# Moving GpSimd's split of the last expert's weights behind the writing of the last gates

**Trace summary.** One profiled execution on the slowest core, in us unless ns is written; L12 is line 12 of the kernel. 1 busy time (PEld: TensorE's weight loads), 2 busy tenths in 40 slices (PEclk: granted clock), 3 DMA queues, 4 the chain that ended last, 5 costly groups with the idle time before them and its releaser, 6 DMA issues.

```text
span 206.2 us, 4440 instructions; the slowest of 8 cores (202.0 to 206.2 us)
## 1 busy us (share of the span) xinstructions
PE 196.9 (95%) x1484; PEld 157.9 (77%) x1484; DVE 152.9 (74%) x387; ACT 163.8 (79%) x398; POOL 128.8 (62%) x180
## 2 busy tenths in 40 slices
PE   6797999999999999999999999999998999998994
PEld 6795667677587687578687677877988999986894
DVE  1258899999777669887789775746799866789473
ACT  2048789989899679799677987986797999997880
POOL 2543344899998786799777997559278100699200
PEclk9999999999999999999999999999999999999999
DMA  4950049217433114433003021000000008600001
GB/s 90 292 161 0 0 116 245 52 24 184 109 103 97 46 55 106 102 103 102 2 2 103 0 67 40 2 0 5 0 0 0 5 3 166 244 0 0 2 3 51
DMA packets 14022, 13.83 MB, mean 67 GB/s; under 512 B 1576, under 2 KB 10920, under 8 KB 14000
## 3 DMA queue, kind: packets, MB, share of 16 engines
q1 hardware_dynamic: 13424, 13.35, 24.5%
q10 hardware_dynamic: 576, 0.20, 0.4%
HBM read 10.12 MB, written 0.28 MB: 50 GB/s over the span
## 4 chain that ended last, share of the span: by engine, by line
PE 69%; DVE 10%; DMA 8%; ACT 5%; POOL 2%; issue 2%; SPq 2%; DVEq 0%; ACTq 0%
PE bank_s L316 13%; PE bank_o L412 13%; PE bank_t L330 12%; PE bank_s L435 6%; PE bank_qkv L272 5%; DVE t_KL L713 4%; DMA t_PT<-gates 4%; PE bank_yu L367 4%; DMA t_wk<-wkT_dram 3%; PE bank_t L460 3%; PE bank_qkv L299 3%; PE bank_s L285 2%; PE bank_s L460 2%; POOL t_PT L1012 2%; DVE t_nmax L602 2%
## 5 line engine op out<-in xcount | busy, mean ns | idle before, releaser
L767 POOL TENSOR_SCALAR t_prob<-t_prob,t_rden 128x512 f32<-128x512 f32 x64 | 45.2, 709 | 23.7 <-DVE t_rden L615 22.1
L602 DVE TENSOR_REDUCE t_nmax<-bank_s 128x1 f32<-128x512 f32 x64 | 43.8, 685 | 11.2 <-PE bank_s L316 10.1
L500 ACT ACTIVATE t_prob<-bank_s,t_nmax 128x512 f32<-128x512 f32 x64 | 44.2, 690 | 6.2 <-DVE t_nmax L602 5.5
L515 ACT ACTIVATE t_PT<-bank_t 128x512 f32<-128x512 f32 x64 | 38.2, 598 | 9.3 <-PE bank_t L330 9.0
L330 PEld LDWEIGHTS bank_t<-t_ident,t_prob 128*128 128x128 f32 x256 | 30.9, 140 | 10.6 <-POOL t_prob L767 2.1
L330 PE MATMUL bank_t<-t_ident,t_prob 128*128 128x128 f32 x256 | 38.7, 274 | 0.0
L713 DVE TENSOR_TENSOR t_KL<-t_prob,t_KH 128x256 fp32r<-128x256 f32 (+1 forms) x54 | 29.2, 557 | 11.6 <-ACT t_KH L569 11.3
L316 PE MATMUL bank_s<-t_KH,t_Q 128*128 128x512 f32 x64 | 31.1, 487 | 1.3 <-DVE t_Q L577 0.9
L412 PE MATMUL bank_o<-t_PT,t_V 128*64 128x256 f32 x256 | 31.2, 385 | 0.0
L559 ACT ACTIVATE t_prob<-bank_s,t_b 128x256 f32<-128x256 f32 (+1 forms) x54 | 26.8, 495 | 5.3 <-PE bank_s L435 5.0
L316 PE MATMUL bank_s<-t_KL,t_Q 128*128 128x512 f32 x64 | 25.3, 396 | 0.0
(11 more groups left out here) (233 smaller groups left out, 448.5 us busy)
## 6 DMA issues: line engine op xcount, KB each, us to landing
t_raw<-w1r_dram SPq DMA_DIRECT2D x8, 256.0 KB, 2.8
t_raw<-w2r_dram SPq DMA_DIRECT2D x8, 256.0 KB, 3.7
t_PT<-gates SPq DMA_DIRECT2D x8, 256.0 KB, 6.4
t_KH<-t_KH SPq DMA_DIRECT2D x6, 256.0 KB, 3.1
t_KL<-t_KL SPq DMA_DIRECT2D x6, 256.0 KB, 4.0
t_wk<-wkT_dram SPq DMA_DIRECT2D x2, 256.0 KB, 7.0
t_wq<-wqT_dram SPq DMA_DIRECT2D x1, 512.0 KB, 8.3
t_wv<-wvT_dram SPq DMA_DIRECT2D x1, 512.0 KB, 9.1
```

The source lines that it names most:

```text
L500: act.activation(prob[:, r, :], bank_s[k % RING_S][:], ACT.Exp, bias=nmax[:, r:r + 1], accum_out=den[:, r:r + 1]).then_inc(exp_done, 1)
L515: act.activation(PT[:, g % GQ, :, i * P:(i + 1) * P], bank_t[kt % RING_T][:].rearrange("p (a q) -> p a q", a=IT), ACT.Copy).then_inc(t_out, 1)
L602: dve.tensor_reduce(nmax[:, r:r + 1], bank_s[k % RING_S][:], AX.X, ALU.max, negate=True).then_inc(max_done, 1)
L767: pool.tensor_scalar(prob[:, r, :], prob[:, r, :], rden[:, r:r + 1], 1.0, ALU.mult, ALU.mult).then_inc(p_scaled, 1)
```

**Timings so far.**

| what | value |
|---|---|
| time, median of 3 runs | 210.16 us (208.07 to 210.37) |
| profiled execution, its own time | 208.02 us |
| its span, slowest core (cores 202.0 to 206.2) | 206.2 us |
| busy PE / DVE / ACT / POOL | 95% / 74% / 79% / 62% of the span |
| granted clock of TensorE | 1.00 on all cores |
| gates written (last), VectorE | 164.07 us |
| last gates back from memory | 180.2 us |
| first use of expert 9's weights | about 193 us |

**Task.**

```python
def _experts_mlp(x, g, W1, b1, W2, b2):
    xn = _rmsnorm(x, g)
    h = jnp.einsum('btc,ech->bteh', xn, W1) + b1
    h = jax.nn.gelu(h, approximate=False)
    return jnp.einsum('bteh,ehc->btec', h, W2) + b2
...
    h_s = _experts_mlp(u, g_shared, W1_s, b1_s, W2_s, b2_s).sum(axis=-2)
    scores = jax.nn.sigmoid(u @ centroids)
    gpk, i_topk = jax.lax.top_k(scores, K)
    gk = gpk / scores.sum(axis=-1, keepdims=True)
    routed_all = _experts_mlp(u, g_routed, W1_r, b1_r, W2_r, b2_r)
    routed_topk = jnp.take_along_axis(routed_all, i_topk[..., None], axis=2)
    h_r = (gk[..., None] * routed_topk).sum(axis=-2)
    return u + h_s + h_r
...
h = _layernorm(x, axis=-1) * (1 + ca) + sa
x = x + ga * _L0_attn_ref(h, L0_attn_wq, L0_attn_wk, L0_attn_wv, L0_attn_wo)
h = _layernorm(x, axis=-1) * (1 + cb) + sb
x = x + gb * _L0_ffn_ref(h, ...)
```

**Patch.** Slots 82 and 84 to 87 no longer split anything. GpSimd makes the remaining five steps (45 to 49, all of expert 9) after its last slot, when VectorE has written the gates of all four token blocks, and before it waits for the gates that come back from memory.

```diff
-SPLIT_PLAN = ((9, 33), (34, 38), (39, 43), (44, 45), (46, 48), (49, 51), (52, 53), (54, 56), (68, 73), (82, 83), (84, 88))
+SPLIT_PLAN = ((9, 33), (34, 38), (39, 43), (44, 45), (46, 48), (49, 51), (52, 53), (54, 56), (68, 73))
...
             for k in range(LAST):
                 pool_slot(pool, k)
+            pool.wait_ge(gate_ready, QUADS)
+            for i in range(len(SPLIT_SLOTS), 5 * E):
+                split_step(pool, i)
             for s in range(1, SUMS):
                 if s % 4 == 1:
                     pool.wait_ge(gate_loaded[s // 4], 64)
```

**Effect.** Change in run time: -0.56%.

The changed kernel took 208.62 us (median of 22 runs) where the kernel before, run beside it, took 209.26 us. The ratio is 0.9944, with a 95% interval of 0.9917 to 0.9972: by it the change is about 1.2 us faster, with 0.6 to 1.7 us in the interval. A second set of runs gave 0.9955 (0.9919 to 0.9992).

What follows compares the result with a forecast made beforehand. The prediction took TensorE to set the pace, its stops mostly ended by VectorE's residual pass. Minus 0.54, plus about 0.8, minus about 0.4 made roughly minus 0.1 us against a 210.16 us median; it forecast 209.8 us, range 207.7 to 211.2.

Steps and rivals of the forecast that it cites:

- two of its terms: TensorE's stops leaving the old place, minus 0.54 us, and the stop at 188.87 shrinking, minus about 0.4 us.
- The step that was mis-sized: At the split's old place, 152.78 to 158.26: TensorE's stops of 0.21 and 0.33 us leave the path, 0.54 us.
- The step on the new stops: Behind the last gate, about 164.3 to 169.7: slower residual passes make new TensorE stops of 0.5 to 1.0 us.
- The step on the last stop: At 188.87, where the gates' way to memory and back ends: the 0.64 us stop may shrink by up to 0.5 us.
- The strongest way to a slower kernel: VectorE has no slack behind ScalarE's gate copy; all 2.8 us reach TensorE, about 212.4 us; over 1% slower given 0.10.

**Why the prediction was right, and which step of it missed.**

The forecast was no difference above 1% (209.8 us, 207.7 to 211.2). Measured was 208.62 us, 0.56% faster with an interval of 0.28 to 0.83%. The overall reading held: one load is moved from one place to another, and what it costs is nearly the same at both. That the sum came near was in part luck, since two of its terms missed by 0.6 and 0.4 us in opposite directions, and the granted clock was not in it.

**The main cause.** The time moved so little because the same sharing costs nearly as much at either place. GpSimd's split lengthens VectorE's residual passes, which TensorE waits for. Taking it away before the routing won 1.17 us of TensorE's time, and putting it behind the last gate cost 0.94 us, so 0.23 us was left at the first expert sum, on every core. With the last expert not split at all, the lead at that sum was 1.23 us and the mean span of a core 0.85 us shorter than with the change. With the split done at both places, the sum came 1.08 us later than before, and the kernel took 1.0% longer. That is shown.

**What the rest of the gain is.** When both kernels were run again, the mean span of a core was 204.97 us before and 204.49 us with the change, 0.48 us less. Where the granted clock was the same (0.9860 before, 0.9863 on the 77 of 96 core records that fell with the change) the change took 0.28 us less, with a standard error of 0.16 us, which fits the 0.23 us. The other 0.2 us is that 19 of the 96 records kept the full clock and took 203.68 us, and none of the 240 of the kernel before did. Whether the 0.23 us reaches the end at full clock is not settled: in a later set, cores at 0.995 or more took 204.10 us with the change and 204.05 us before, uncertain by 0.3 us.

What stays open is why more cores keep their clock with the change: no trace of the kernel before with a fall near the end was taken, so the link between the moved stop and the clock is argued, not shown. It rests on an order in one set of runs. None of 96 core records kept the full clock without any split, 19 of 96 with the split behind the gates, and 45 of 96 with the split started after the first expert sum, where no lead at all was left at the second sum and the mean span was still 0.43 us shorter than before. In the traces, without any split the clock had begun to fall before 175 us on all eight cores; with the split behind the gates on four of eight (and on two more after 180 us), and in another trace on none by then; with the split still later on none before 180 us and on four after it.

**The step that was mis-sized.** The prediction took the cost of TensorE's stops from the idle time in brackets, 0.21 + 0.33 = 0.54 us. They cost 1.17 us, because a matmul's recorded 0.28 us covers the first 0.16 us of a gap between starts that are otherwise 0.12 us apart, and the next start behind each stop was also 0.1 us late. The start-to-start steps have the true cost. By the same error the gates were expected 0.5 us sooner and came 1.2 us sooner. The sum gave minus 0.1 us from 210.16 us, so about 210.1; no term gives the 209.8 us that was forecast.

**The step on the new stops held.** The stops that the split makes at its new place were put at 0.5 to 1.0 us and cost 0.94 us. The sharing comes some ten microseconds later than before (the split starts 20.0 us instead of 9.7 us after the start of the third token block's score on GpSimd), not eight as forecast. A still later place, behind the first sum, was no cheaper and took back the whole lead of 1.2 us.

**The step on the last stop missed.** The stop near the end was to shrink by up to 0.5 us since gates come sooner. It stayed: 0.26 to 1.27 us on the seven cores of the kernel before that have it (0.64 on the one that the forecast read), 0.59 to 1.28 us on the four cores of the changed kernel that have it. Sooner gates make GpSimd add the experts' sums sooner, beside residual passes with two inputs in SBUF. The pass ahead of the fourth sum took over 1.1 us (up to 1.79, alone 0.69) on 13 of 24 cores with the change and on 4 of 24 before. In the mean of the full-clock cores the fourth sum started 0.2 us later, which is less than its spread of 0.4 us from core to core.

**The strongest way to a slower kernel**, in which all of the 2.8 us that VectorE's passes were to lose reach TensorE, did not come: the passes beside the split lost 2.2 us, and 0.94 us of it reached TensorE. It did come, in another form, when GpSimd did not wait for the gates: three routing steps of 64 elements took 1.25, 0.65 and 1.32 us instead of 0.21 to 0.23, TensorE stopped for 2.59 us in one piece, on six of eight cores its granted clock then fell to 0.50 for a while, and the kernel took 211.11 us. The wait in the change is what keeps it from being slower.

The Trainium skill, on the page "SBUF — State Buffer", section "Who interferes with whom", says that a VectorE instruction with two SBUF inputs contends with a GpSimd instruction that reads SBUF, and one with a single SBUF input outside the two-port modes does not. The traces agree: beside GpSimd's additions a residual pass with both inputs in SBUF took 1.12 to 1.78 us (0.69 alone), and two of the same size that read one input from PSUM took 1.28 us together, 0.64 each.

**What to carry to other kernels.**

Price a short stop of TensorE from the steps between the starts of its matmuls, not from the idle time that the profile prints, which here showed less than half. When GpSimd work has to go somewhere, look first for small two-input VectorE instructions that stand in the order ahead of what TensorE needs: here they lasted about as long as the GpSimd step beside them. And a result that arrives earlier is not a gain by itself; follow what it lets start, and what that runs beside.

**What the runs showed of the hardware that I had not expected.**

A VectorE instruction with two SBUF inputs on 64 elements a partition, 0.22 us alone, took 1.25 to 1.32 us beside a GpSimd step of 1.26 to 1.34 us, in the kernel whose split does not wait for the gates.

The granted clock fell to 0.81 of full speed for up to about 20 us near the end, in pairs of cores: in one trace cores 4 to 7 from before 175 us on, cores 0 and 1 after 180 us, and cores 2 and 3 not at all. The stretches of core 1 of the changed kernel (busy times of the engines, then granted clock, DMA share, GB/s):

```profile
175.00:180.00 5.00, 5.00 (x30) 4.36 (x29) 3.87 (x6) 4.69 (x10) 5.00 (x7) 1.00 0.14 51
180.00:185.00 5.00, 5.00 (x21) 4.16 (x20) 4.75 (x6) 4.50 (x9) 4.71 (x5) 0.83 0.00 0
185.00:190.00 5.00, 4.41 (x17) 3.31 (x17) 4.44 (x7) 3.38 (x6) 4.05 (x3) 0.81 0.00 0
190.00:195.00 5.00, 5.00 (x25) 4.30 (x24) 2.50 (x4) 3.84 (x8) 0.20 (x1) 0.81 0.00 2
```
